# An attention loop in which one projection and one residual addition change places

### Which function is being tuned?

```python
x = x + tanh(g_xattn[0]) * xattn(ctx, layernorm(x), ctx, mask, Wq, Wk, Wv, Wo, bo)
x = x + tanh(g_ffn[0]) * ffn(layernorm(x), ...)        # shared + one of 8 routed experts

def xattn(key, query, value, mask, Wq, Wk, Wv, Wo, bo):
    ...
    product = einsum('bqhd,bkhd->bhqk', q, k)
    product = where(mask == 0, -1e20, product) / sqrt(hd)
    score = softmax(product, axis=-1)
    out = einsum('bhqv,bvhd->bqhd', score, v).reshape(b, q_len, d)
    return out @ Wo.T + bo
```

### Which lines change?

On TensorE, the products that write the mask are split from those of the scores, and `project(b-3)` is put between them. On VectorE, `residual(b-3)` is put ahead of the first maximum of batch b. No operation is added or taken away, and no wait changes its condition.

```diff
             def step_of(b, j, front, mid, back, q2, ...):      # VectorE
+                if back:
+                    residual(b - 3)
                 if front:
                     take_max(b, 0)
-                if back:
-                    residual(b - 3)
                 if front:
                     shift(b, 0)
                     take_max(b, 1)
...
-            def scores(b, j, qs):                              # TensorE
+            def masks(b):
                 ge(pe, shifted, 2 * b)
                 for g in range(G):
                     nc.tensor.matmul(PS[:, g, 0:GK], identb[:], maskneg[:]..., start=True, stop=False)
 
+            def scores(b, j, qs):
                 for n, (x, k) in enumerate(((0, 0), (1, 0), (0, 1))):
...
                 if front:
-                    scores(b, j, q2)
+                    masks(b)
                 if back:
                     project(b - 3)
+                if front:
+                    scores(b, j, q2)
                 if after:
                     transpose_shifted(b - 1, 1)
```

### What did one profiled run look like?

The page is one execution under the profiler, slowest core; times in us unless marked ns, Lnnn a source line. Parts: engine busy times, 40 slices in busy tenths (PEclk is TensorE's granted clock), DMA queues, the critical chain, the costliest instruction groups (busy, mean ns, idle before and its releaser), DMA issues.

```text
span 622.8 us, 19746 instructions
## 1 busy us (share of the span) xinstructions
PE 482.4 (77%) x6634; PEld 390.8 (63%) x6634; DVE 497.1 (80%) x1235; ACT 332.0 (53%) x942; POOL 390.7 (63%) x701
## 2 busy tenths in 40 slices
PE   0038999989988988988998998852338999888891
PEld 0015777766766766776776776642118888888881
DVE  6456998899899899889889999928977777777751
ACT  0124565665675675666666666522206666556650
POOL 5004675677787788778778788754402565656653
PEclk9999999999999999999999999975558999999996
DMA  8922112222322321321321321000112322222110
GB/s 227 246 81 75 55 55 80 67 61 78 87 70 65 95 72 60 93 74 55 93 71 54 92 75 33 15 31 9 33 54 70 95 68 67 71 68 67 33 35 9
DMA packets 74089, 44.21 MB, mean 71 GB/s; under 512 B 6866, under 2 KB 71454, under 8 KB 74032
## 3 DMA queue, kind: packets, MB, share of 16 engines
q1 hardware_dynamic: 66240, 32.39, 19.0%
q0 software_dynamic: 4352, 8.53, 4.1%
q10 hardware_dynamic: 3440, 2.55, 1.5%
HBM read 34.32 MB, written 9.65 MB: 71 GB/s over the span
## 4 chain that ended last, share of the span: by engine, by line
PE 42%; DVE 35%; issue 12%; DMA 2%; another core or an unknown queue 2%; SPq 2%; POOL 1%; ACT 1%; DVEq 1%; POOLq 0%; ACTq 0%
DVE mx L531 6%; PE PS L1202 5%; DVE sc L536 5%; PE PS L1036 4%; DVE rspread L541 4%; PE PS L1044 4%; PE PS L1198 4%; PE PS L1052 4%; PE PS L1179 3%; PE PS L1186 3%; PE PS L1026 3%; PE PS L1084 3%; DMA X<-in_x 2%; PE PS L1020 2%
## 5 line engine op out<-in xcount | busy, mean ns | idle before, releaser
L847 ACT ACTIVATE shared<-PS 124x640 f32<-124x640 f32 x128 | 89.4, 698 | 88.3 <-PE PS L1036 87.7
L531 DVE TENSOR_REDUCE mx<-PS 128x8 f32<-128x616 f32 x128 | 101.5, 793 | 17.3 <-PE PS L1026 12.7
L355 POOL TENSOR_TENSOR vm<-lent,ownhead 124x192 f32<-124x192 f32 x128 | 73.1, 591 | 63.3 <-PE PS L1052 62.2
L536 DVE TENSOR_TENSOR sc<-PS,mx 128x616 f32<-128x616 f32 x128 | 102.0, 797 | 3.2
L1036 PE MATMUL PS<-ident,sc 128*124 128x128 f32 x640 | 95.8, 281 | 3.8 <-ACT shared L847 1.4
L453 POOL DMA_INDIRECT out<-lent,X x72 | 75.6, 1050 | 25.5 <-issue 25.5
L1036 PEld LDWEIGHTS PS<-ident,sc 128*124 128x124 f32 x640 | 70.7, 141 | 19.0 <-issue 17.2
L541 DVE RECIPROCAL rspread<-PS 128x128 f32<-128x128 f32 x64 | 60.8, 950 | 21.4 <-PE PS L1052 16.4
L401 POOL DMA_INDIRECT rows<-pay,pay_i x64 | 69.1, 1079 | 12.0 <-issue 10.9
L1044 PE MATMUL PS<-shared,ownhead 124*32 124x128 f32 x1536 | 55.8, 278 | 16.7 <-DVE X L552 15.7
L367 POOL TENSOR_TENSOR kbd_hi<-kp_hi,rowsel 128x308 fp32r<-128x308 f32 x64 | 45.3, 708 | 23.0 <-DVE kp_lo L524 19.1
(11 more groups left out here) (190 smaller groups left out, 1093.7 us busy)
## 6 DMA issues: line engine op xcount, KB each, us to landing
lent<-in_ctx SPq DMA_DIRECT2D x64, 154.0 KB
X<-rows SPq DMA_DIRECT2D x72, 66.0 KB
X<-in_x SPq DMA_DIRECT2D x8, 512.0 KB, 9.9
ctxq<-in_ctx SPq DMA_DIRECT2D x16, 154.0 KB
lent<-in_ctx SPq DMA_DIRECT2D x16, 128.0 KB
lent<-in_ctx SPq DMA_DIRECT2D x16, 120.0 KB
lent<-in_ctx SPq DMA_DIRECT2D x16, 94.0 KB
lent<-in_ctx SPq DMA_DIRECT2D x16, 86.0 KB
```

The lines of the kernel that those rows point to most:

```text
L355: ins = nc.gpsimd.tensor_tensor(vm[:, j % 2, v], ctxv[:, s, j, 2 * v:2 * v + CH].rearrange("r c (u v d) -> r c u v d", u=2, v=2)[:, :, :, ...
L531: nc.vector.tensor_reduce(mx[:, u], scores_of(u), AX.X, ALU.max).then_inc(mx_done, 1)
L536: nc.vector.tensor_tensor(sc[:, u, 0:2 * GK].rearrange("p (g i k) -> p g i k", g=2, k=SK), scores_of(u), mx[:, u].unsqueeze(3).broadcast_t ...
L847: nc.scalar.activation(PT[:, s, u, :], PS[0:CR, 4:6, :].rearrange("r v c -> r (v c)")[:, 0:CP * P], ACT.Exp, scale=float(1.0 / np.sqrt(HD) ...
```

### How fast was the old version?

| | |
|---|---|
| median of 3 runs | 624.48 us (623.47 to 626.43) |
| profiled execution, own time | 624.6 us |
| its span | 622.8 us |
| TensorE matmuls busy | 482.4 us, 77% |
| VectorE busy | 497.1 us, 80% |
| ScalarE busy | 332.0 us, 53% |
| GpSimd busy | 390.7 us, 63% |
| chain that ended last, by engine | TensorE 42%, VectorE 35%, issue 12% |

### What did the forecast say?

Neither engine alone but a loop through both was taken to bound it: 5.45 us a batch, 21.8 for four, plus three longer steps, 23.9 against 22.8 a quad; about 17 us over 15 quads, so 642 us (630 to 652, 8 in 10).

### Did it help?

Slower: a run takes 5.2% more time than it did.

The changed kernel took 658.97 us (median of 10 runs, 650.9 to 661.99) against 624.27 us (621.43 to 627.41): 34.7 us more. The ratio of the means is 1.0523, 95% interval 1.0479 to 1.0567; it leaves out two runs of the changed kernel that lie over 1.5% above its fastest. The direction was forecast; the size was twice the 17.5 us of the forecast.

A forecast was written before the change was run, and what follows sets the result against it.

The forecast's parts named there:

- The loop through `oT`, projection, scores, maxima and shifts sets the pace: Attention loop: the change closes a loop from one batch to the next, about 5.45 us a batch, 21.8 us for four.
- VectorE's other work outlasts projection and scores: After another normalisation, 1.44 us of other VectorE work plus the residual outlasts projection and scores by about 0.5 us.
- The head sums no longer wait for the residual, and this gives something: TensorE's head sums: the residual no longer queues behind a 0.8 us maximum; they had waited 15.7 us in all.
- The quad comes to 23.9 us from 22.8, 17 us in all: Attention loop: each quad takes 1.1 us more, over 15 full quads about 17 us.
- From a maximum to the end of the normalisation VectorE takes 4.25 us: VectorE, ordinary step: 4.44 us less some 0.2 us of residual, which now runs under the scores.
- The logits delay the weighing by an estimated 0.4 us: One of three longer steps of a quad: where logits delay the weighing, an estimated 0.4 us is added.
- The routing work ahead of the normalisation only lengthens the step: Step with routing places ahead of the normalisation: VectorE's stretch is 5.60 us instead of 4.44, 1.15 more.
- The strongest way to the other side: Projection finds `oT` mostly ready, most of the 15.7 us wait goes: about 613 us; faster by over 0.5% given 0.07.

The follow-up runs named there:

- the filled kernel: The changed kernel plus twelve overwritten mask products in each quad's first step from the fourth quad on; 648.48 us, and 649.17 us when run beside the changed kernel.

### Why the prediction had the direction right and the size wrong

The main cause of the loss is the place of the scores on TensorE: put behind the projection, they wait for the normalised `oT` of an earlier batch. Before, in a quad of the trace, TensorE began the scores of the next batch between 1.25 us ahead of the start of `oT` and 0.09 us behind it, while VectorE was still at the reciprocal, the routing work or the normalisation; in the changed kernel they begin 0.75 us or more behind it in all four steps. VectorE's timeline shows what this does to the next maximum in the first step of a quad, the one after the routing work (start, duration, operation). Before:

```profile
201.77 0.28 DVE L546 TENSOR_TENSOR oT<-PS,rspread 128x128 f32<-128x128 f32 x1
...
202.20 0.80 DVE L531 TENSOR_REDUCE mx<-PS 128x8 f32<-128x616 f32 x1
```

And changed:

```profile
216.97 0.28 DVE L546 TENSOR_TENSOR oT<-PS,rspread 128x128 f32<-128x128 f32 x1
...
218.45 0.80 DVE L531 TENSOR_REDUCE mx<-PS 128x8 f32<-128x616 f32 x1 [0.21 <-PE PS L1027]
```

From the start of `oT` the maximum begins 0.43 us later before, and 1.48 us later in the changed kernel, behind a wait for the scores. With TensorE's new order alone, the residual left in its old place, the kernel took 651.32 us against 619.78, a ratio of 1.0503; the whole change gave 1.0523 and, measured again, 1.0581. With VectorE's new order alone it took 633.72 us (1.0187), so that part costs something by itself; added to TensorE's it makes no difference in time that clears the noise. A lower clock of TensorE, told of below, adds to the order. On one chip the kernel before took 621.11 us and the changed one 656.44 us; with mask products that are overwritten at once put where TensorE would wait for `oT` in the first step, the clock stayed up and the changed kernel took 649.17 us. So the order cost 28.1 us and the clock 7.3 us.

- *The loop through `oT`, projection, scores, maxima and shifts sets the pace.* Right in the first and the third step of a quad; in the fourth VectorE's other work outlasts projection and scores, as forecast, and in the second the loop runs another way, as told below. In the changed kernel's trace the projection waits 36.9 us for `oT` instead of 15.9. With TensorE's old order put back in the first step of each quad alone, that step fell to 5.40 us, from 5.78 at full clock and 6.29 with the half clock in.
- *The head sums no longer wait for the residual, and this gives something.* The wait went, 0.5 us instead of 15.7, but it gave little, as most of it does not lie on the new loop: with TensorE's part alone 14.3 us of it were left, and the kernel took 651.32 us, against 648.48 us on the same chip for the whole change with the idle stretch filled. The residual's new place has a price that the forecast left out: ahead of the maximum it makes VectorE wait for the projection first. With VectorE's part alone the residual waits 27.3 us for it in all, against 2.8 before, and the kernel took 633.72 us against 619.78.
- *The quad comes to 23.9 us from 22.8, 17 us in all.* This step failed: its terms were mis-sized. At full clock, with the idle stretch filled, the quad takes 24.38 us, against 22.61 us over 13 quads before (the forecast read one pair of quads). The first step takes 5.78 us, where 5.45 was forecast, the second 6.19 instead of 5.85, the third 5.57 instead of 5.45; the fourth 6.84 instead of 7.1, which gives a little back. The order alone cost 28.1 us, not 17.
- *From a maximum to the end of the normalisation VectorE takes 4.25 us, since the residual gives back 0.2 of 4.44.* This is the first and third steps' miss. With the idle stretch filled, VectorE takes 4.36 us in the third step, against 4.43 before (means over 13 quads), so the residual gave back 0.07 us; in the first step it takes 4.52 us, as before the change. The other half of the loop was sized rightly: the maximum begins 1.50 us after the start of `oT` in the third step, where the forecast's terms give 1.48 with the 0.29 us of `oT` itself.
- *The logits delay the weighing by an estimated 0.4 us.* This is the second step's miss. There the chain does not run through the maxima but down TensorE, from the projection to the weighing that the reciprocal waits for, as the changed kernel's chain of waits shows (start, duration, work):

```profile
198.03 0.30 DVE oT L546
198.34 0.04 issue
198.38 0.49 PE PS L1061 x2
198.87 0.63 PE PS L1027 x12
199.50 0.70 PE PS L1037 x5
200.19 0.44 PE PS L1011 x4
200.63 0.79 PE PS L1045 x24
201.42 0.99 PE PS L1085 x8
202.41 0.84 PE PS L1053 x24
203.25 0.02 issue
203.27 0.06 DVE rspread L541
203.32 0.82 issue
204.14 0.13 DVE lgq L560
204.27 0.29 DVE oT L546
```

  From `oT` to `oT` that is 6.24 us. Before, TensorE was the chain here too, and the same stretch took 5.84 us (206.47 to 212.31) with the scores in it; but they began as `oT` began and waited for nothing:

```profile
206.51 0.63 PE PS L1026 x10
207.14 0.42 PE PS L1060 x2
```

  What is new is that TensorE, its masks written, stands still for 0.49 us until `oT` is done, before it projects and writes the scores.
- *The routing work ahead of the normalisation only lengthens the step.* That missed its second price, which the forecast had no term for. In one quad of the changed kernel's trace TensorE idles 0.43 us ahead of the masks of the next batch and 1.62 us behind them, and in 7 of the quads of each profiled execution of the changed kernel the granted clock then fell to its lower level, 1.2 GHz, for 3 to 7 us: the head sums of one such stretch took 1.51 us instead of 0.86. The Trainium skill, "TensorE: Matmul & The Clock Gate", section "What's actually happening", describes a gate with a half and a full rate set by how busy the engine has been; the trace agrees, with 1.00 and 0.50 as the levels that lasted. Side by side on one chip, filling the idle stretch, which kept the loop at 1.00, gave back 7.3 us. In the two profiled executions of that pair 13 quads differ by 5.2 us, and 3.7 us of that lie in the first step (a mean of 6.09 us against 5.81 from one `oT` to the next).
- *The strongest way to the other side, 613 us, if `oT` were mostly ready.* It was not: the projection waits 1.62 us for it behind the routing work and 0.49 us behind the third step's reciprocal.

What stays open: the clock fell in some quads and not in others that had the same waits. It fell in the loop only with both parts of the change in. With TensorE's part alone one wait for `oT` was 1.49 us, without the 0.43 us ahead of the masks; with VectorE's part alone there were 0.42 us ahead of the masks, and waits for `oT` of about 1 us at most; both loops stayed at 1.00. What tips it was not tried.

### What carries over to other kernels?

Before an operation is moved ahead of another in an in-order engine, see what the operation that now comes later feeds, and what the one put ahead of it waits for: here scores that needed only old data were put behind a product that needs the newest, and work that ran under VectorE's reciprocal became a link in the loop of most batches. Sum each step of the loop along both engines, since the longer of the two paths counts, and take the period from many rounds. Where a new wait leaves TensorE idle, look at the granted clock of the stretch behind it, not only at the wait.

### What did the runs show of the hardware that was not expected?

The half clock came late. In one quad of the changed kernel, after waits of 0.43 and 1.62 us, TensorE worked at least 1.2 us at 1.00, and the fall to 0.50 then held for 3.0 us and more in which the engine was busy all the time. The delay was not fixed: in the second profiled execution it was between about 0.5 and 1.9 us, an estimate from half-microsecond windows. Work that is thrown away pays for itself here: twelve more mask products a quad, 1.74 us, made the kernel 7.3 us faster, because they ran where TensorE had waited and the clock stayed at 1.00 in the loop.

Not all of the half clock is lost time. The second profiled execution of the changed kernel had some 24 us of its loop at half clock; it took 653.55 us, 4.4 us more than the median of the filled kernel beside it, and the medians differ by 7.3 us. The first part of a slow stretch runs beside maxima and shifts that VectorE needs anyway. The Trainium skill, "TensorE: Matmul & The Clock Gate", section "Terms", puts the penalty at about the time below full rate times the share of pulses left out. By that, as an estimate from the 24 us, it would be about 12 us; the measured difference is smaller, and it decides.
